# A graph layer on one core: gathers in two bursts, x's products and one-hots moved ahead

## What was changed

The gathers of the second batch (h = 1) of a round get a wait of their own: for a new semaphore that TensorE counts up once in every round, behind the first block of the round's first unit, or where the round has no unit, right after the edge work. In a block, two of the four dense products come ahead of the one-hot products and two stay behind them. On VectorE, the one-hots of a block are issued ahead of the reads of the table into registers, and the table of units is read behind `z_lows` and `z_rests`.

```diff
@@ gather (GpSimd)
                     pool.wait_ge(round_done, k - LAG - 3)
+                if h == 1 and k >= LAG + 4:
+
+                    pool.wait_ge(round_half, k - LAG - 2)
@@ block_sum (TensorE)
+                pe.wait_ge(x_ready[h], k + 1)
+                for g in range(G - 2):
+                    dense(g)
                 pe.wait_ge(hot_ready, b + 1)
...
-                pe.wait_ge(x_ready[h], k + 1)
-                dense(0).then_inc(hots_used[h], 1)
-                for g in range(1, G - 1):
-                    dense(g)
+                dense(G - 2).then_inc(hots_used[h], 1)
                 dense(G - 1).then_inc(y_done[h], 1)
@@ the loop of rounds (TensorE)
                 edge_round(k)
-                for_units(pe, mybir.EngineType.PE, k - LAG, unit)
+                done, now = read_units(mybir.EngineType.PE, k - LAG)
+                with pe.If(now <= done):
+                    pe.sem_inc(round_half)
+
+                def unit_and_half(u):
+                    block_sum(u, 0)
+                    with pe.If(u <= at):
+                        pe.sem_inc(round_half)
+                    block_sum(u, 1)
+
+                with pe.If(now > done):
+
+                    first_unit = pe.alloc_register(None)
+                    pe.reg_alu(first_unit, done, 0, ALU.max)
+                    at = pe.snap(first_unit, min_val=0, max_val=PAIRS - 1)
+                    with pe.Fori(at, now) as u:
+                        unit_and_half(u)
                 pe.sem_inc(round_done)
@@ one_hots (VectorE): load_steps and window_of's definition, ahead of the one-hots before, now stand behind them
-                _, (*firsts, further, looped) = load_steps(mybir.EngineType.DVE, b, 0, G + 2, G * CHUNKS // 2)
...
                 dve.wait_ge(hots_used[h], k + 1)
...
                 nc.vector.tensor_tensor(
                     onehot[h][:, :, :, :].rearrange("p s a (n d) -> p s (a n) d", d=2),
...
                     ALU.is_equal).then_inc(hot_ready, 1)
+
+                _, (*firsts, further, looped) = load_steps(mybir.EngineType.DVE, b, 0, G + 2, G * CHUNKS // 2)
@@ dve_round (VectorE)
-                units_of_round = read_units(mybir.EngineType.DVE, k - LAG)
                 z_lows(k - 3)
                 z_rests(k - 2)
-                run_units(dve, *units_of_round, unit)
+                for_units(dve, mybir.EngineType.DVE, k - LAG, unit)
```

More of the change, by code:

```diff
@@ L228, in gnn_residual_layernorm @@
         round_done = sem("round_issued_by_pe")
+        round_half = sem("first_block_issued_by_pe")
         yout_free = sem2("yout_free")
@@ L933, in one_hots @@
                 b = 2 * k + h
-                _, (*firsts, further, looped) = load_steps(mybir.EngineType.DVE, b, 0, G + 2, G * CHUNKS // 2)
-                firsts = [nc.s_assert_within(f, 0, CHUNKS - (5 if g == 0 else 2), skip_runtime_bounds_check_because="so the table is made")
-                          for g, f in enumerate(firsts)]
                 dve.wait_ge(hots_used[h], k + 1)
[L938 to L941, removed]
                 nc.vector.tensor_tensor(
@@ L948, in one_hots, with window_of @@
                     ALU.is_equal).then_inc(hot_ready, 1)
+                _, (*firsts, further, looped) = load_steps(mybir.EngineType.DVE, b, 0, G + 2, G * CHUNKS // 2)
+                firsts = [nc.s_assert_within(f, 0, CHUNKS - (5 if g == 0 else 2), skip_runtime_bounds_check_because="so the table is made")
+                          for g, f in enumerate(firsts)]
+                def window_of(g):
+                    nc.vector.tensor_copy(z_window[h][:, SLOT[g]:SLOT[g] + TAKEN[g], :],
+                                          z[:, bass.ds(firsts[g], TAKEN[g]), :, :].rearrange("p s q c -> p s (q c)")
+                                          ).then_inc(window_ready, 1)
                 for g in range(G):
```

## What the kernel has to compute

```python
msg = jnp.concatenate([x[row], edge_attr], axis=1)   # 64 + 32 features
msg = msg @ W1 + b1                                   # 128
agg = jax.ops.segment_sum(msg, col, num_segments=x.shape[0])
out = jnp.concatenate([x, agg], axis=1) @ W2 + b2     # 64
return _layernorm(x + out, axis=-1)
```

## The kernel as it stood

| what | value |
|---|---|
| time, median of 3 runs | 962.48 us (957.78 to 963.95) |
| profiled execution: its own time | 965.45 us |
| profiled execution: span | 963.6 us |
| PE / PEld busy | 612.2 us (64%) / 548.4 us (57%) |
| DVE / ACT / POOL busy | 478.9 (50%) / 400.5 (42%) / 420.0 us (44%) |
| chain that ended last | PE 50%, issue 30%, another core or an unknown queue 6%, DVE 4% |
| granted TensorE clock, mean | 0.725 |

### One profiled run, no edit

The page is one execution under the profiler, slowest core; times in us unless marked ns, Lnnn a source line. Parts: engine busy times, 40 slices in busy tenths (PEclk is TensorE's granted clock), DMA queues, the critical chain, the costliest instruction groups (busy, mean ns, idle before and its releaser), DMA issues.

```text
span 963.6 us, 25778 instructions
## 1 busy us (share of the span) xinstructions
PE 612.2 (64%) x7686; PEld 548.4 (57%) x7687; DVE 478.9 (50%) x1043; ACT 400.5 (42%) x2013; POOL 420.0 (44%) x422
## 2 busy tenths in 40 slices
PE   3286775675677576665765776576675674747664
PEld 2266674664666465565664666465565564647653
DVE  5476445454447455364454446455365342537453
ACT  0113454454455354454453555354454352516321
POOL 8654545444435545455345335435444436320000
PEclk9566778677778677786676677677787675758765
DMA  3223434445345434445344345434435332423201
GB/s 59 32 33 61 94 68 85 89 77 100 63 79 106 97 68 85 89 74 102 65 78 95 67 78 109 89 69 84 93 69 101 70 60 42 92 40 82 54 24 45
DMA packets 331507, 71.47 MB, mean 74 GB/s; under 512 B 274321, under 2 KB 325199, under 8 KB 331472
## 3 DMA queue, kind: packets, MB, share of 16 engines
q1 hardware_dynamic: 267312, 51.79, 26.3%
q0 software_dynamic: 12544, 12.87, 7.9%
q10 hardware_dynamic: 51616, 6.41, 4.3%
HBM read 45.37 MB, written 25.60 MB: 74 GB/s over the span
## 4 chain that ended last, share of the span: by engine, by line
PE 50%; issue 30%; another core or an unknown queue 6%; DVE 4%; DVEq 3%; SPq 2%; ACT 2%; POOL 1%; ACTq 1%; DMA 0%; POOLq 0%
PE ps_y L571 24%; PE ps_y L562 12%; PE ps_z L498 8%; PE ps_t L490 4%; SPq L347 1%; SPq L349 1%; ACT square L685 1%; PE ps_y L608 1%; DVEq L234 1%; PE ps_x L628 1%; DVE z_window L939 1%; DVE z L824 1%; DVE x_t L983 1%; DVE onehot_x L974 1%
## 5 line engine op out<-in xcount | busy, mean ns | idle before, releaser
L465 POOL DMA_INDIRECT feat<-in_x,src_idx x392 | 411.3, 1049 | 430.8 <-PEq L641 300.5
L571 PE MATMUL ps_y<-z_window,onehot 128*128 128x64 bf16 x5292 | 286.5, 215 | 239.2 <-issue 229.4
L571 PEld LDWEIGHTS ps_y<-z_window,onehot 128*128 128x128 bf16 x5292 | 243.9, 113 | 282.5 <-issue 265.2
L685 ACT ACTIVATE square<-ps_y 128x64 bf16<-128x64 f32 x784 | 162.3, 238 | 217.3 <-PE ps_y L562 208.6
L562 PE MATMUL ps_y<-wx,x_t 128*128 128x128 f32 x784 | 156.0, 359 | 9.8 <-issue 9.7
L654 ACT ACTIVATE feat_t<-ps_t 97x512 f32<-97x512 f32 x98 | 58.0, 595 | 245.8 <-remote 204.6
L685 ACT ACTIVATION_READ_ACCUMULATOR square<-ps_y 128x1 f32 x784 | 159.4, 223 | 0.0
L944 DVE TENSOR_TENSOR onehot<-node_of_col,dst_in_group 128x2304 bf16<-128x2304 bf16 x98 | 132.6, 1353 | 45.2 <-issue 44.9
L562 PEld LDWEIGHTS ps_y<-wx,x_t 128*128 128x128 f32 x784 | 135.9, 260 | 12.6 <-issue 12.3
L824 DVE TENSOR_TENSOR z<-z_rest,z 128x512 f32 (+1 forms) x49 | 33.9, 691 | 181.7 <-ACT z L677 126.0
L498 PE MATMUL ps_z<-wz,feat_t 97*128 97x64 f32 x784 | 106.6, 295 | 24.9 <-issue 18.8
(11 more groups left out here) (146 smaller groups left out, 179.0 us busy)
## 6 DMA issues: line engine op xcount, KB each, us to landing
xin<-in_x SPq DMA_DIRECT2D x388, 48.0 KB
out<-yout SPq DMA_DIRECT2D x97, 192.0 KB
xin<-in_x SPq DMA_DIRECT2D x396, 16.0 KB
out<-yout SPq DMA_DIRECT2D x99, 64.0 KB
feat<-in_x,src_idx POOLq DMA_INDIRECT x392
feat<-in_edge_attr ACTq DMA_DIRECT2D x97, 64.0 KB
z<-in_src SPq DMA_DIRECT2D x1, 192.0 KB
z<-in_dst SPq DMA_DIRECT2D x1, 192.0 KB
```

The costliest lines, as they stand in the source:

```text
L465: nc.gpsimd.indirect_dma_start(out=feat[h][:, feat_at(k) + c, 0:C], out_offset=None, in_=x[:, :], in_offset=bass.IndirectOffsetOnAxis(ap=s ...
L571: nc.tensor.matmul(ps_y[h][:, col:col + C], onehot[h][:, slot, a, :], z_window[h][:, slot, part * C:(part + 1) * C], start=False, stop=Fal ...
L685: sq = nc.scalar.activation(square[:, q, :], ps_y[h][:, q * C:(q + 1) * C], ACT.Square, accum_out=sumsq[:, h, q:q + 1])
```

## Measured

Faster: a run takes 5.5% less time than it did.

| kernel | median | range | runs |
|---|---|---|---|
| before | 961.57 us | 957.31 to 969.27 | 10 |
| after | 914.53 us | 902.42 to 923.33 | 10 |

The medians take in some slower executions of the kernel after, and the ratio is that of the fast ones alone: 0.9447, with a 95% interval of 0.9402 to 0.9491, that is 5.5% faster. The profiled execution after has a span of 913.2 us at a mean granted clock of 0.719 (963.6 us at 0.725 before).

The account below looks back on a forecast made before the run. TensorE's issue, set by the gathers, was taken to bound the loop. A round of 6.4 + 3.1 + 6.4 + 0.6 = 16.5 us against 17.2 saves 0.7 in 40 rounds, 28 us: 936 us, range 890 to 1000.

Parts of the forecast that it names:

- The saving of a round: Per round of the loop: splitting the gathers and moving two x products saves 0.7 us, in 40 rounds 28 us.
- The 16.5 us for a round after: Estimated round: 6.4 us first burst, 3.1 rest of block one, 6.4 second burst, 0.6 left of block two.
- The round of 17.2 us: The profiled round before the change: 10.5 us of gathers, 1.2 of tail, 5.6 of TensorE work not fitting under them.
- a round of 17.9 us: Slower case: block two starves and leaves 2.0 us, or edge work waits; rounds 17.9 us or more, kernel about 992.
- Two of x's products moved ahead of the one-hots: In each block, two of four x products moved ahead, so that more TensorE work can hide; no separate size given.
- VectorE's one-hots ahead of the table reads: On VectorE, one-hots issued ahead of table reads save time that does not end the round; no size given.
- the starving comes from the gathers and ends about 1.2 us behind the last: In the profiled round, TensorE hardly issues, operands ready, until 1.2 us after the last gather; over the run 229.4 us idle.
- the strongest way to the other side: Block two starves after some 20 products, or edge work waits for late gathers; slower by over 1% had chance 0.36.

## Looking back

### Why the prediction was wrong: the saving of a round, the moved products and the clock

The direction was right and the size was not: 936 us was forecast against 962.48, a gain of 26 us. The gain was 47 us by the medians (961.57 to 914.53) and 5.5% by the ratio.

The main cause of the gain is the split of the gathers. While GpSimd works on indirect gathers, TensorE runs some 46 products, counted from the first gather, and then hardly issues until they are over. Before, it stopped so in each of the 39 rounds from the seventh to the forty-fifth. With the split it stopped beside the first burst in 6 of them only, as the edge work and block one mostly reach that number when the four gathers are over, and beside the second in 38, and its idle time in a round fell from 6.05 us to 3.52. With the split alone the kernel took 0.916 of the time before, and without it, with all the rest of the change, 0.9998. That it is the gathers, and not their bytes, is borne out by replacing them by plain transfers with the same bytes and packets through the same queue: the idle time ahead of the one-hot products fell from 239.2 us to 27.6. Those transfers were over in about 4.2 us, though, and a burst of them as long as the gathers was not tested. The Trainium skill, page "GPSIMD Engine Reference", section "When to use GPSIMD", says that cores of GpSimd generate the descriptors of the transfers issued through it. In these traces a gather of 128 rows keeps GpSimd for 1,049 ns on average and the plain transfer for 536; no run here shows the cores themselves.

The steps, one by one:

- The saving of a round, 0.7 us (from 17.2 to 16.5): this is the step that failed. It came from giving each of the two bursts its 5.2 us of gathers and a tail of 1.2 us in which TensorE stands still, so that the split was charged with one tail more, and edge work and block one were put at 9.5 us, the rest of the round at 7.0. With the split alone the two took 7.95 and 7.21 us on average, with 0.58 us of idle time in the first: the stall of the first burst was nearly gone, tail and all. A round took 15.16 us, where on the same chip it took 17.58 with the rest of the change and no split (a kernel as fast as the one before). So the split is worth 2.4 us a round, where the sum gave it and the moved products together 0.7.
- The 16.5 us for a round after: 16.52 was measured, and that is luck. The two halves were 9.25 and 7.26 us, but in the first TensorE idled for 0.53 us only. The time was filled by the low clock and not by the wait that was put there.
- The round of 17.2 us that was taken as the base was one of the short ones: the mean of the 37 rounds with one unit was 17.72 us. So the saving per round was 1.2 us instead of 0.7, and by the two profiles 43.9 us from the seventh round to the forty-fifth instead of 28. (28 us off 962.48 give 934, not 936; and a round of 17.9 us gives 990, not 992.)
- Two of x's products moved ahead of the one-hots, counted as work that hides under the gathers: this failed too, the other way. With the split in place they cost 3.4 to 4% of the time before (split alone 0.916, with the moved products 0.951; with VectorE's one-hots ahead of the table reads 0.906, with both 0.945). Idle time in a round stayed at 3.6 us; time at the lower clock rose from 5.99 us a round to 8.16, and a message product (edges times W1 and W2) from 321 ns to 373.
- The clock had no term in the sum at all. In the whole change TensorE was busy 60 us longer on the same 7,686 products. The test of it: six more products a round at the end of block two brought the time from 0.945 to 0.919 (on two chips, by the ratio to the kernel before on each) and the time at the lower level from 8.76 us a round to 3.46, with the idle time unchanged.
- That the starving comes from the gathers and ends about 1.2 us behind the last: held in the main. Before, the last stop ended 1.1 us (median) behind the last gather, and in the whole change 0.65 us behind the second burst.
- VectorE's one-hots ahead of the table reads, said to save time that ends nothing: true while the gathers stand in one burst, where it and the moved products together changed nothing (0.9998). With the split it brought a further 1% (0.916 to 0.906, intervals apart), perhaps since TensorE then comes to block one earlier. That reason is argued, not shown.
- The end of the run, for which nothing was forecast, was 8.9 us shorter in the profile after. The cause stays open: the kernel without the split, on the other chip, was nearly as short there as with it (114.1 us from the last round's first gather to the end, against 112.9 in the whole change and 112.3 with the split alone).

What the prediction named as the strongest way to the other side, that block two starves and takes back what block one wins, did happen in half: block two starved, in one profiled round behind 42 of its one-hot products and not some 20, and 110 of the 229 us of waiting without a cause are left. It did not turn the sign.

The Trainium skill, page "TensorE: Matmul & The Clock Gate", Part 1, says that the lower clock is the default and that activity releases it. The trace with six more products a round agrees: the mean granted clock rose from 0.719 to 0.839. Which part of a round decides the level is not settled: the split with and without the moved products idles for the same 3.6 us a round, at 8.16 and 5.99 us of low clock.

### What to carry to other kernels

When indirect gathers run beside a loop of short instructions, look for engines that stop with nothing to wait for; let the gathers go in small bursts, each over before the engine has used up what it can still issue. Before a stall is shortened, look at which work the low clock falls on: here a third of the split's gain (0.916 to 0.945) went into the same products at the lower level. Test the parts of a change one by one, and beside each other: the moved products, harmless without the split (0.9998, together with VectorE's order), cost 3.4% with it.

### What the runs showed of the hardware

- TensorE did not stop at the first gather, but behind some 46 products issued from there on: after 4.5 us in the kernel before and after 2.3 us in the second burst of the whole change, with the same median and the same least number, 43.
- While GpSimd worked on indirect gathers, not TensorE alone issued late. Before, 16 gathers in a row ran from 831.84 to 851.56 us, and ScalarE stood idle for 14.26 us, until 853.30, before an activation whose input TensorE had finished at about 842 us.
- A starving TensorE still issued, about one product each 0.75 us, and the granted clock fell from 2.4 to 1.2 GHz.
- Adding work can save time: 294 products more, of 0.50 us each on average, took the kernel with the whole change from 0.9447 of the time before to 0.9186, on another chip; on that chip the whole change without VectorE's order took 0.9506.
- In the whole change 30 of the 37 rounds took 16.9 us on average, most of them with the clock high for 6.83 us and low for about 10.2; the other seven, with 10.24 us or more at the high level, took 14.8 us, with the same 108 slot products.
